# A new order for the work ahead of the main loop: tokens first, ScalarE centres the first tiles, VectorE makes all remainders

## Chip, cores and metric

The kernel runs on the eight cores of one Trainium2 chip, with no exchange between them. The metric is the device time of the slowest core, in microseconds (us): 881.75 is the median of three runs (881.45 to 883.68).

## What is computed

```python
x = query                                     # (8, 1024, 512)
x = x + attention(layernorm(x), in_proj_weight, out_proj_weight)   # 16 heads of 32, causal
x = x + ffn(layernorm(x))
# ffn: a gated recurrence over the leading axis of 8, then
# h = tanh(x @ wo.T + c_final @ uo.T + bo)
def layernorm(x): return (x - mean(x)) / sqrt(var(x) + 1e-5)
```

The change touches only the first layer normalisation of batches 0 and 1 and the preparation of the attention weights.

## The kernel before

**Work of a core.** Each core takes every eighth query token of each batch (128 queries), and all 1024 tokens of a batch as keys and values. Matrix products run in float16 with each operand split into a high and a low part (`PASSES`: high with high, high with low, low with high), so each tile that feeds TensorE is made twice: a copy into float16 (high), and what is left, tile minus copy, in float16 (low, "remainder").

**One written order.** `timeline()` (from L126) writes a list of steps, and each engine walks the same list and carries out what it has under a step's name. So each engine's queue is in the order of that list, and the DMA queue too: SyncE (SP) has stages of its own under the same names. Engines meet through semaphores. The list has the work ahead of the loop, then 32 groups (eight batches, four groups of four heads), each with eight units of scores, exponentials and values, with the projections of later groups and the normalisation of later batches in between, then the recurrence.

**Weights** (numbered 0: keys, 1: queries, 2: values, 3: out-projection, called w_o). For each, `weight_tops` takes the largest magnitude of each partition (VectorE, L1374), `weight_turn` turns it across partitions (TensorE L843, VectorE L1381), `weight_split` makes a power-of-two scale from it (VectorE, L1322 to L1395) and the high part (ScalarE), and `weight_low` the low part. Where `by_gpsimd(i)` holds (weights 0 and 3), ScalarE takes two passes, first scaling in place (L1012, L1014), and GpSimd makes the remainder (L1249). For the other two ScalarE takes one pass (L1016) and VectorE the remainder (L1408). w_o is loaded into the place of weight 0, once its remainder is done (L601).

**Tokens of batch 0.** Eight tiles of 128 tokens, two in one load (L561), in two halves. VectorE takes statistics (`token_stats`, L1331) and aggregates them (L1336); GpSimd adds epsilon and raises to -0.5 (`first_moments`, L1231, L1233). VectorE normalises a tile in place (`first_normalise`, L1351), ScalarE makes the high part (`first_high`, L1029), the remainder of even tiles is made by GpSimd (L1240) and of odd ones by VectorE (L1357). TensorE transposes both parts (`first_turn`, L778) and ScalarE (L1036) and VectorE (L1363) copy the result into `xn`, by turns. `keys(n, half, part)` projects keys of group n; the first half of the tokens is enough for `half` 0. Key remainders are `keys_low` (VectorE L1442), and after the second half SP copies the stacks by twelve DMAs (L641). `queries_low` does the same for the queries (L650).

**Batch 1** is normalised in the transposed layout: its moments go to DRAM (`moments_out`, L618) and come back spread over all partitions (`moments_in`, L626). Then for each of four chunks: centre (VectorE L1416 or GpSimd L1266), scale (VectorE L1423), high part (ScalarE L1044), remainder (GpSimd L1276 or VectorE L1432). The chunks start beside value tiles 6 and 7. `second_loads` loads chunks 2 and 3 and tokens of batch 2, and SP has this stage behind the query copies and two feed-forward pieces (`masks`).

**Up to the loop.** `values_in(0, t)` projects the values of tile t (TensorE L767, copy by ScalarE L1073, remainder by VectorE L1447). Between the tiles stand the first group's score maxima (`max_chunk`, TensorE L868 and L874, VectorE L1469 and L1472), then `max_parts` (VectorE splits the maxima, L1482 and L1483) and `max_rows` (TensorE L884). `scores(0, 0)` opens the loop.

**PSUM banks.** Products that are read once share three banks by turns (`work_uses`); the numbering follows the list. `take(use)` lets TensorE into a bank only when whoever read its last content (three uses back) is done. For keys this is the remainder (`k_done`), for a weight's maximum the reduction (`w_all`):

```python
stage, *at = FILLED_BY[use - WORK_BANKS]
if stage == "weight_turn":
    pe.wait_ge(w_all, at[0] + 1)
if stage == "keys":
    pe.wait_ge(k_done, 2 * at[0] + at[1] + 1)
```

Of the kernel before, what the change touches and what calls it, by code (L numbers as in the profile page):

```python
# [127 lines left out]
def timeline():  # L128
# [22 lines left out]
    add("constants")  # L151
    def first_tiles(half, *stages):
# [36 lines left out]
    keys(1, 1)  # L189
    add("token_stats", 1, 0)  # L190
    add("token_stats", 1, 1)
    add("keys_low", 1, 0)
    for t in range(TT):
# [14 lines left out]
        if t == 3:  # L208
            add("weight_split", 3)
            add("weight_low", 3)  # L210
# [136 lines left out]
def build(nc, a):  # L347
    with ExitStack() as ctx:
# [11 lines left out]
        def scratch(name, shape, dt):  # L360
# [43 lines left out]
        power = sb("power", [P, TT], F32)  # L404
        stats2 = sb("stats2", [P, 6], F32)
# [3 lines left out]
        top, all_top, floor, scale, inv = (sb(name, [P, 5], F32) for name in  # L409
                                           ("top", "all_top", "floor", "w_scale", "w_inv"))  # L410
        exp_scale, y_scale = sb("exp_scale", [P, 1], F32), sb("y_scale", [P, 1], F32)
        piece_tops = sb("piece_tops", [P, 2, FF // 2, EC], F32)
        ff_top, ff_all, ff_floor = (sb(name, [P, 1], F32) for name in ("ff_top", "ff_all", "ff_floor"))
# [58 lines left out]
        first_normed, first_high, first_low, first_turned = sem("first_normed"), sem("first_high"), slots("first_low"), slots("first_turned")  # L472
# [40 lines left out]
        def by_gpsimd(i):  # L513

            return i in (0, 3)
# [33 lines left out]
        def _(sp):  # L549
# [453 lines left out]
        def _(act):  # L1003
# [3 lines left out]
            def weight_split(r):  # L1007
                act.wait_ge(w_scaled, r + 1)
                for i in range(ROUNDS[r][0], min(ROUNDS[r][1], 4)):
                    if by_gpsimd(i):  # L1010

                        nc.scalar.activation(w_raw[i], w_raw[i], ACT.Copy, scale=scale[:, i:i + 1]).then_inc(w_in_place, 1)  # L1012
                        act.wait_ge(w_in_place, i // 3 + 1)
# [157 lines left out]
            run({"masks": masks, "first_high": first_high_, "first_copy": first_copy,  # L1171
# [7 lines left out]
        def _(pool):  # L1179
# [47 lines left out]
            def first_moments(half):  # L1227
                some = slice(half * TT // 2, (half + 1) * TT // 2)
                pool.wait_ge(var_done, half + 1)
                pool.wait_ge(made, MADE_FIRST)  # L1230
                nc.gpsimd.tensor_tensor(var_eps[:, some], token_moments[:, 1, some], eps[:, some], ALU.add).then_inc(eps_added, 1)  # L1231
                pool.wait_ge(eps_added, half + 1)
                nc.gpsimd.tensor_tensor(token_moments[:, 1, some], var_eps[:, some], power[:, some], ALU.pow).then_inc(moments_done, 1)  # L1233

            def first_low_(t):

                if t % 2:
                    return
                pool.wait_ge(first_high, t + 1)
                nc.gpsimd.tensor_tensor(first_parts[:, t, 1], xs_first[:, t], first_parts[:, t, 0], ALU.subtract  # L1240
                                        ).then_inc(first_low[0], 1)

            def weight_low(i):
                if by_gpsimd(i):
                    pool.wait_ge(w_high, i + 1)
                    if i:

                        pool.wait_ge(w_done, i)
                    nc.gpsimd.tensor_tensor(w_parts[i][:, 1], w_raw[i], w_parts[i][:, 0], ALU.subtract).then_inc(w_done, 1)  # L1249

            def token_moments_(b):
# [3 lines left out]
                pool.wait_ge(eps_added, b + 2)  # L1255
# [44 lines left out]
            run({"constants": constants, "first_moments": first_moments, "first_low": first_low_,  # L1300
# [7 lines left out]
        def _(dve):  # L1308
# [40 lines left out]
            def first_normalise(t):  # L1349
                dve.wait_ge(moments_done, t // (TT // 2) + 1)  # L1350
                nc.vector.tensor_scalar(xs_first[:, t], xs_first[:, t], token_moments[:, 0, t:t + 1], token_moments[:, 1, t:t + 1],  # L1351
                                        ALU.subtract, ALU.mult).then_inc(first_normed, 1)

            def first_low_(t):
                if t % 2:
# [29 lines left out]
            def weight_split(r):  # L1385
# [3 lines left out]
                power_of_two(floor[:, some], all_top[:, some], 1e-15)  # L1389
                after(nc.vector.tensor_scalar(inv[:, some], floor[:, some], 1.0 / W_TOP, None, ALU.mult))  # L1390
# [155 lines left out]
            def piece_scale():  # L1546
                dve.wait_ge(ff_reduced, 1)
                power_of_two(ff_floor[:, :], ff_all[:, :], 1e-15)
                after(nc.vector.tensor_scalar(ff_inv[:, :], ff_floor[:, :], 1.0 / FF_TOP, None, ALU.mult))
# [125 lines left out]
```

## Time and profile before

| what | value |
|---|---|
| median of three runs | 881.75 us (881.45 to 883.68) |
| the profiled execution's own time | 882.0 us |
| its span on core 1, the slowest | 880.2 us |
| spans of the eight cores | 868.3 to 880.2 us (core 7: 879.9) |
| TensorE busy | 747.3 us (85%) |
| VectorE busy | 572.4 us (65%) |
| ScalarE busy | 462.1 us (53%) |
| GpSimd busy | 381.0 us (43%) |

The span runs from the first to the last instruction of a core; the 1.8 us beside it lie around the program. Engines are PE (TensorE), DVE (VectorE), ACT (ScalarE), POOL (GpSimd) and SP (SyncE, which issues the DMAs). Busy time is a share of the whole span, so for this change only the first 100 us are of interest: what each engine does in them, and what it waits for.

### The profile page before, as it was taken

The page shows a single profiled execution, that of the slowest core. Times are in us where ns is not written, and L with a number is a line of the kernel's source. Part 1 is how long each engine was busy: PE and PEld are TensorE (multiplying, and loading weights), DVE is VectorE, ACT ScalarE, POOL GpSimd, SP SyncE. Part 2 cuts the span into 40 slices and gives each one's busy share as a digit, 9 for nine tenths or more (in the row PEclk, how much of TensorE's full clock was granted, in tenths as well). Part 3 has the DMA queues.
Part 4 walks back from the last instruction along what each step waited for, and adds up shares of the span by engine and source line. Part 5 has one row for each costly group of instructions (what it writes and reads, how often), then busy time and mean ns, then how long its engine had stood idle before and what let it go on. Part 6 is the DMA issues. An engine that isn't in the chain of part 4 may idle for free.

```text
span 880.2 us, 21001 instructions; the slowest of 8 cores (868.3 to 880.2 us)
## 1 busy us (share of the span) xinstructions
PE 747.3 (85%) x8242; PEld 476.0 (54%) x8242; DVE 572.4 (65%) x1220; ACT 462.1 (53%) x940; POOL 381.0 (43%) x374
## 2 busy tenths in 40 slices
PE   1576779798889999989898898899978998999992
PEld 0242345454446455544554454446544568999991
DVE  5785956984875888598668768665534525344347
ACT  3323546554655666666566766666746553233223
POOL 5425526754754575375446545752323330000002
PEclk9989899999999999999998999999999999999997
DMA  8636164555466465655664555534835600300002
GB/s 261 193 71 188 43 190 129 175 150 168 132 179 201 119 191 151 200 143 172 176 182 130 171 151 157 168 94 123 282 98 168 212 29 14 122 2 2 2 3 96
DMA packets 74658, 119.71 MB, mean 136 GB/s; under 512 B 26176, under 2 KB 37440, under 8 KB 72512
## 3 DMA queue, kind: packets, MB, share of 16 engines
q1 hardware_dynamic: 74560, 118.37, 45.7%
q8 instruction: 66, 1.08, 0.5%
q14 instruction: 32, 0.26, 0.1%
HBM read 75.28 MB, written 14.74 MB: 102 GB/s over the span
## 4 chain that ended last, share of the span: by engine, by line
PE 39%; SPq 17%; DVE 15%; DMA 11%; issue 8%; POOL 6%; ACT 3%; DVEq 0%; ACTq 0%; POOLq 0%
PE ps L767 31%; SPq L641 13%; DMA ks<-kstage 3%; POOL pt L1283 2%; PE ps L919 2%; DVE xt L1423 2%; DMA xt<-in_x_t 2%; SPq L650 2%; PE ps L901 2%; DMA piece<-in_w_ff 1%; POOL xn L1276 1%; DMA moments<-moments_dram 1%; PE ps L868 1%; POOL xt L1266 1%; PE ps L874 1%
## 5 line engine op out<-in xcount | busy, mean ns | idle before, releaser
L1283 POOL TENSOR_TENSOR pt<-p,pt 128x512 f16<-128x512 f32 (+7 forms) x256 | 204.4, 804 | 283.9 <-ACT p L1096 283.3
L767 PE MATMUL ps<-xn,w_in 128*128 128x512 f16 (+1 forms) x1152 | 219.9, 338 | 2.0 <-DVE xn L1363 1.8
L767 PE MATMUL ps<-w_in,xn 128*128 128x512 f16 x768 | 189.5, 386 | 0.9 <-DVE xn L1432 0.7
L1093 ACT ACTIVATE pt<-ps,exp_scale 128x512 f16<-128x512 f32 (+7 forms) x256 | 127.8, 499 | 93.6 <-PE ps L903 93.5
L767 PEld LDWEIGHTS ps<-xn,w_in 128*128 128x128 f16 x1152 | 90.4, 101 | 86.0 <-issue 24.3
L1096 ACT ACTIVATE p<-ps,exp_scale 128x512 f32<-128x512 f32 (+7 forms) x256 | 128.4, 502 | 2.8 <-POOL pt L1283 2.8
L919 PEld LDWEIGHTS ps<-v,pt 128*128 128x128 f16 x2048 | 95.6, 98 | 47.6 <-issue 4.0
L1472 DVE CUSTOM_DVE_ANT_0 unmaxed<-ps,mask_q,mx_from 128x512 bf16<-128x512 f32 x128 | 93.6, 748 | 40.8 <-PE ps L874 39.2
L767 PEld LDWEIGHTS ps<-w_in,xn 128*128 128x128 f16 x768 | 73.6, 99 | 79.0 <-issue 5.8
L919 PE MATMUL ps<-v,pt 128*128 128x65 f16 x2048 | 105.7, 194 | 0.7 <-POOL pt L1283 0.3
L1469 DVE CUSTOM_DVE_ANT_0 unmaxed<-ps,mask_q 128x512 bf16<-128x512 f32 x64 | 43.7, 685 | 70.1 <-PE ps L868 70.1
L901 PE MATMUL ps<-qs,ks 128*128 128x128 f16 (+7 forms) x1024 | 78.9, 197 | 9.2 <-ACT qs L1079 7.7
L1153 ACT ACTIVATE xs<-ps,gate_bias,gate_scale 128x128 f32<-128x128 f32 x96 | 37.0, 454 | 80.9 <-PE ps L767 80.9
L1073 ACT ACTIVATE v<-ps 128x512 f16<-128x512 f32 x64 | 39.2, 612 | 62.8 <-PE ps L767 62.8
L767 PE MATMUL ps<-kstage,w_in 128*128 128x128 f16 x1152 | 69.2, 221 | 0.0
L874 PE MATMUL ps<-ks,qs 96*128 96x512 f16 x128 | 49.8, 392 | 22.5 <-DVE mx_late L1469 12.5
L767 PE MATMUL ps<-v,xn 128*128 128x128 f16 x1152 | 68.4, 219 | 0.0
L767 PEld LDWEIGHTS ps<-kstage,w_in 128*128 128x128 f16 x1152 | 66.4, 99 | 0.2
L901 PEld LDWEIGHTS ps<-qs,ks 128*128 128x128 f16 x1024 | 52.7, 98 | 24.8 <-ACT qs L1079 20.2
L767 PEld LDWEIGHTS ps<-v,xn 128*128 128x128 f16 x1152 | 65.4, 98 | 0.2
L1266 POOL TENSOR_TENSOR xt<-xt,moments 128x1024 f32<-128x1024 f32 x25 | 59.8, 2392 | 10.0 <-DMA moments<-moments_dram 5.5
L1298 POOL TENSOR_TENSOR pt<-pt,xt 128x512 f32<-128x512 f32 x4 | 6.0, 1502 | 129.3 <-ACT xt L1169 129.3
(138 smaller groups left out, 1013.9 us busy)
## 6 DMA issues: line engine op xcount, KB each, us to landing
ks<-kstage SPq DMA_DIRECT2D x384, 64.0 KB, 2.0
piece<-in_w_ff SPq DMA_DIRECT2D x64, 256.0 KB, 4.2
xt<-in_x_t SPq DMA_DIRECT2D x26, 512.0 KB, 4.9
xs<-in_x_nat SPq DMA_DIRECT2D x24, 512.0 KB, 6.3
ff_dram<-piece_parts SPq DMA_DIRECT2D x32, 256.0 KB, 3.3
moments<-moments_dram SPq DMA_DIRECT2D x7, 1024.0 KB, 7.7
pt<-in_x_nat SPq DMA_DIRECT2D x8, 512.0 KB, 8.8
xn<-ff_dram SPq DMA_DIRECT2D x4, 1024.0 KB, 10.1
```

The costliest lines, as they stand in the source:

```text
L641: sp.dma_start(ks_v[r * D:(r + 1) * D, n % K_SLOTS, h], kstage_v[h * D:(h + 1) * D, l]).then_inc(k_stacked, 16)
L767: last = nc.tensor.matmul(out, lhs(x, e), rhs(y, e), start=start and e == 0 and k == 0, stop=stop and e == EC - 1 and k == len(PASSES) - 1 ...
L874: nc.tensor.matmul(ps[:, MAXB + count % 2, :], qs[0:3 * D, b % 2, g, h, :], ks_v[0:3 * D, n % K_SLOTS, h, 0:HALF], start=True, stop=True). ...
L901: nc.tensor.matmul(bank[:, h, 0:NQ - u * OWN], ks_v[:, n % K_SLOTS, h, u * P:(u + 1) * P], qs[:, b % 2, g, h, u * OWN:NQ], start=h == 0, s ...
L919: last = nc.tensor.matmul(bank[:, h], pt_v[:, u, l, h, :], v_v[:, b % 2, u, g * HG + h, :], start=(u, h, l) == (0, 0, 0), stop=(u, h, l) = ...
L1073: nc.scalar.activation(v_v[:, b % 2, t, :, 0:D], work(use).rearrange("p (h d) -> p h d", h=H), ACT.Copy).then_inc(v_high, 1)
L1093: nc.scalar.activation(pt_v[:, u, 0, :, u * OWN:NQ], bank, ACT.Exp, scale=exp_scale[:, 0:1])
L1096: nc.scalar.activation(p32[:, count % 2, :, 0:columns], bank, ACT.Exp, scale=exp_scale[:, 0:1]).then_inc(exp_done, 1)
L1266: nc.gpsimd.tensor_tensor(chunk_at(b, e), chunk_at(b, e), moments_v[:, 0], ALU.subtract).then_inc(centered, 1)
L1283: nc.gpsimd.tensor_tensor(pt_v[:, u, 1, :, u * OWN:NQ], p32[:, count % 2, :, 0:NQ - u * OWN], pt_v[:, u, 0, :, u * OWN:NQ], ALU.subtract). ...
L1469: nc.vector.tensor_tensor_reduce(unmaxed[:, count % 2], ps[:, MAXB + count % 2, :], mask_q[:, HALF:T], 1.0, MASKED, ALU.add, ALU.max, mx_l ...
L1472: nc.vector.tensor_tensor_reduce(unmaxed[:, count % 2], ps[:, MAXB + count % 2, :], mask_q[:, 0:HALF], 1.0, mx_from[:, h:h + 1], ALU.add, ...
```

## The change

The list ahead of the loop gets a new order, and some work changes its engine. The token pairs 0 and 1 are loaded ahead of weight 0. Normalising a tile of batch 0 is no longer one VectorE instruction: ScalarE subtracts the mean (Identity with a bias of minus the mean, which GpSimd makes in one more small instruction), and scales while it makes the high part; VectorE makes the remainders of all tiles, scaling in the same instruction. Weight 0 is handled as weights 1 and 2 are (one ScalarE pass, VectorE's remainder). The second half of the keys of group 0 goes ahead of weight 1, the queries ahead of the value weight (2), and the keys of group 1 around it. w_o's maximum is moved from beside the queries to after value tile 2, its split from after value tile 3 to after value tile 4. The power-of-two steps of a scale are one instruction shorter.

```diff
-    weights(0)
     add("token_stats", 0, 0)
     add("token_stats", 0, 1)
     add("first_moments", 0)
+    add("weight_tops", 0)
+    add("weight_turn", 0)
     add("token_stats", 0, 2)
-    first_tiles(0, "first_normalise", "first_high")
+    first_split(0)
+    add("weight_split", 0)
     first_tiles(0, "first_low")
+    first_tiles(0, "first_turn", "first_copy")
     add("weight_low", 0)
     add("token_stats", 0, 3)
     add("first_moments", 1)
-    first_tiles(0, "first_turn", "first_copy")
-    first_tiles(1, "first_normalise", "first_high")
     keys(0, 0)
+    first_split(1)
     first_tiles(1, "first_low")
     add("keys_low", 0, 0)
     first_tiles(1, "first_turn", "first_copy")
     add("fill_ones", 0)
+    keys(0, 1)
     weights(1)
     add("shift_rows", 1)
-    keys(0, 1)
     add("keys_low", 0, 1)
     add("weight_low", 1)
-    weights(2)
     add("queries", 0)
-    add("weight_tops", 3)
+    add("weight_tops", 2)
     add("queries_low", 0)
-    add("weight_turn", 3)
+    keys(1, 0)
+    add("weight_turn", 2)
+    add("weight_split", 2)
+    add("weight_low", 2)
     add("masks")
     add("second_loads")
-    add("weight_low", 2)
     add("shift_rows", 2)
-    keys(1, 0)
     keys(1, 1)
     add("token_stats", 1, 0)
+    add("keys_low", 1, 0)
     add("token_stats", 1, 1)
-    add("keys_low", 1, 0)
...
-        if t == 3:
+        if t == 2:
+            add("weight_tops", 3)
+            add("weight_turn", 3)
+        if t == 4:
             add("weight_split", 3)
             add("weight_low", 3)
...
-            return i in (0, 3)
+            return i == 3
...
             def first_loads():
+                load_tokens(0, 0)
+                load_tokens(0, 1)
                 sp.dma_start(w_raw[0], a["w_att"][0]).then_inc(w_loaded[0], 16)
-                for pair in range(TT // 2):
-                    load_tokens(0, pair)
+                load_tokens(0, 2)
+                load_tokens(0, 3)
...
+            def first_center(t):
+                act.wait_ge(moments_done, t // (TT // 2) + 1)
+                nc.scalar.activation(xs_first[:, t], xs_first[:, t], ACT.Identity, bias=minus_mean[:, t:t + 1]
+                                     ).then_inc(first_centered, 1)
+
             def first_high_(t):
-                act.wait_ge(first_normed, t + 1)
-                nc.scalar.activation(first_parts[:, t, 0], xs_first[:, t], ACT.Copy).then_inc(first_high, 1)
+                act.wait_ge(first_centered, t + 1)
+                nc.scalar.activation(first_parts[:, t, 0], xs_first[:, t], ACT.Copy, scale=token_moments[:, 1, t:t + 1]
+                                     ).then_inc(first_high, 1)
...
+                nc.gpsimd.tensor_scalar(minus_mean[:, some], token_moments[:, 0, some], -1.0, None, ALU.mult
+                                        ).then_inc(eps_added, 1)
...
-            def power_of_two(out, value, least):
-
-                after(nc.vector.tensor_scalar(out, value, least, None, ALU.max))
+            def power_of_two(out, value, least, times=1.0):
+
+                after(nc.vector.tensor_scalar(out, value, least, times, ALU.max, ALU.mult))
...
             def first_low_(t):
-                if t % 2:
-                    dve.wait_ge(first_high, t + 1)
-                    nc.vector.tensor_tensor(first_parts[:, t, 1], xs_first[:, t], first_parts[:, t, 0], ALU.subtract
-                                            ).then_inc(first_low[1], 1)
+                dve.wait_ge(first_high, t + 1)
+                nc.vector.scalar_tensor_tensor(first_parts[:, t, 1], xs_first[:, t], token_moments[:, 1, t:t + 1],
+                                               first_parts[:, t, 0], ALU.mult, ALU.subtract).then_inc(first_low[t % 2], 1)
```

`first_split(half)` lists, for four tiles, the centring of a tile ahead of the high part of the tile before it: centre 0, centre 1, high 0, centre 2, high 1, centre 3, high 2, high 3.

## Rows read from the trace of the kernel before

**Rows 1.** Chain of waits, core 1, toward the loop: start, length in us, what

```profile
65.97 9.57 DMA moments_dram<-token_moments
75.56 7.70 DMA moments<-moments_dram
...
84.60 3.25 DVE xt L1423
87.85 2.24 DVE mparts L1482
90.11 2.05 DVE mparts L1483
```

**Rows 2.** Timeline of TensorE: start, length, operation; in brackets idle time before and releaser

```profile
18.89 1.01 PE L778 MATMUL ps<-ident,v 128*128 128x128 f16 x8 [8.12 <-POOL v L1240]
...
27.98 4.64 PE L767 MATMUL ps<-xn,w_in 128*128 128x512 f16 x12 [1.77 <-DVE xn L1363]
...
38.40 4.44 PE L767 MATMUL ps<-xn,w_in 128*128 128x512 f16 x12
...
49.27 4.28 PE L767 MATMUL ps<-xn,w_in 128*128 128x128 f16 x48
...
58.67 8.24 PE L767 MATMUL ps<-w_in,xn 128*128 128x512 f16 x36
...
67.40 2.76 PE L767 MATMUL ps<-w_in,xn 128*128 128x512 f16 x12
...
92.30 0.27 PE L884 MATMUL ps<-ident,mparts 128*32 128x128 f16 x1 [10.90 <-DVE mparts L1483]
```

**Rows 3.** Timeline of the DMA queue (SP): the copies of the queries

```profile
54.93 7.60 SPq L650 DMA_DIRECT2D qs<-qstage  x12
```

**Rows 4.** Timeline of GpSimd

```profile
15.21 1.03 POOL L1233 TENSOR_TENSOR token_moments<-var_eps,power 128x4 f32<-128x4 f32 x1
...
20.00 4.50 POOL L1249 TENSOR_TENSOR w_in<-v,w_in 128x2048 f16<-128x2048 f32 x1
...
74.71 4.07 POOL L1249 TENSOR_TENSOR w_o<-v,w_o 128x2048 f16<-128x2048 f32 x1 [5.67 <-ACT w_o L1014]
83.39 3.38 POOL L1266 TENSOR_TENSOR xt<-xt,moments 128x1024 f32<-128x1024 f32 x1 [4.60 <-DMA moments<-moments_dram]
```

**Rows 5.** The tile pt: duration min/median/max in ns, of VectorE's remainders

```profile
L1357 DVE TENSOR_TENSOR v<-pt,v x4: 678/1638/4542, 18.9 to 32.3; 128x512 f16<-128x512 f32 x4
```

**Rows 6.** DMA issues from 1.1 to 2.3 us: count, size, median us to landing

```profile
pt<-in_x_nat SPq DMA_DIRECT2D x3, 512.0 KB, 9.3
```

**Rows 7.** Timeline of ScalarE

```profile
0.73 1.28 ACT L1012 ACT_TABLE_LOAD   x1 [0.73 <-PEq L1666]
...
11.89 2.00 ACT L1012 ACTIVATE v<-v,w_scale 128x2048 f32<-128x2048 f32 x1 [9.88 <-DVE w_scale L1395]
...
16.85 1.67 ACT L1029 ACTIVATE v<-pt 128x512 f16<-128x512 f32 x3 [1.01 <-DVE pt L1351]
...
70.20 0.61 ACT L1073 ACTIVATE v<-ps 128x512 f16<-128x512 f32 x1 [2.63 <-PE ps L767]
...
72.72 1.91 ACT L1014 ACTIVATE w_o<-v 128x2048 f16<-128x2048 f32 x1
```

**Rows 8.** Timeline of VectorE

```profile
8.07 2.29 DVE L1374 TENSOR_REDUCE top<-v 128x1 f32<-128x2048 f32 x1 [8.07 <-DMA v<-in_w_att]
...
11.32 0.15 DVE L1323 TENSOR_SCALAR floor<-floor 128x1 uint32<-128x1 uint32 x1
...
11.89 2.47 DVE L1331 BATCH_NORM_STATS2 stats<-pt 128x6 f32<-128x512 f32 x4
...
44.18 2.34 DVE L1408 SCALAR_TENSOR_TENSOR w_in<-v,w_scale,w_in 128x2048 f16<-128x2048 f32 x1
```

**Rows 9.** Timeline of GpSimd on core 7

```profile
73.24 4.07 POOL L1249 TENSOR_TENSOR w_o<-v,w_o 128x2048 f16<-128x2048 f32 x1 [5.67 <-ACT w_o L1014]
...
80.46 3.38 POOL L1266 TENSOR_TENSOR xt<-xt,moments 128x1024 f32<-128x1024 f32 x1 [3.14 <-DMA moments<-moments_dram]
```

More of the change, by code:

```diff
@@ L151, in timeline, with first_split @@
     add("constants")
+    def first_split(half):
+        first = half * TT // 2
+        add("first_center", first)
+        for t in range(first, first + TT // 2):
+            if t + 1 < first + TT // 2:
+                add("first_center", t + 1)
+            add("first_high", t)
     def first_tiles(half, *stages):
@@ L404, in build @@
         power = sb("power", [P, TT], F32)
+        minus_mean = sb("minus_mean", [P, TT], F32)
         stats2 = sb("stats2", [P, 6], F32)
@@ L408, in build @@
         rstd2 = sb("rstd2", [P, 1], F32)
-        top, all_top, floor, scale, inv = (sb(name, [P, 5], F32) for name in
-                                           ("top", "all_top", "floor", "w_scale", "w_inv"))
+        top, all_top, scale, inv = (sb(name, [P, 5], F32) for name in ("top", "all_top", "w_scale", "w_inv"))
         exp_scale, y_scale = sb("exp_scale", [P, 1], F32), sb("y_scale", [P, 1], F32)
         piece_tops = sb("piece_tops", [P, 2, FF // 2, EC], F32)
-        ff_top, ff_all, ff_floor = (sb(name, [P, 1], F32) for name in ("ff_top", "ff_all", "ff_floor"))
+        ff_top, ff_all = sb("ff_top", [P, 1], F32), sb("ff_all", [P, 1], F32)
         ff_inv = sb("ff_inv", [P, 1], F32)
@@ L1012, in weight_split @@
                         nc.scalar.activation(w_raw[i], w_raw[i], ACT.Copy, scale=scale[:, i:i + 1]).then_inc(w_in_place, 1)
-                        act.wait_ge(w_in_place, i // 3 + 1)
+                        act.wait_ge(w_in_place, 1)
                         nc.scalar.activation(w_parts[i][:, 0], w_raw[i], ACT.Copy).then_inc(w_high, 1)
@@ L1169, in output @@
                 nc.scalar.activation(h_out[:, b % 2], pre[:, b % 2], ACT.Tanh).then_inc(h_done, 1)
-            run({"masks": masks, "first_high": first_high_, "first_copy": first_copy,
+            run({"masks": masks, "first_center": first_center, "first_high": first_high_, "first_copy": first_copy,
                  "weight_split": weight_split, "chunk_high": chunk_high, "queries": queries, "keys": keys,
@@ L1230, in first_moments @@
                 pool.wait_ge(made, MADE_FIRST)
+                nc.gpsimd.tensor_scalar(minus_mean[:, some], token_moments[:, 0, some], -1.0, None, ALU.mult
+                                        ).then_inc(eps_added, 1)
                 nc.gpsimd.tensor_tensor(var_eps[:, some], token_moments[:, 1, some], eps[:, some], ALU.add).then_inc(eps_added, 1)
-                pool.wait_ge(eps_added, half + 1)
+                pool.wait_ge(eps_added, 2 * (half + 1))
                 nc.gpsimd.tensor_tensor(token_moments[:, 1, some], var_eps[:, some], power[:, some], ALU.pow).then_inc(moments_done, 1)
-            def first_low_(t):
-                if t % 2:
[L1238 to L1241, printed above, removed]
             def weight_low(i):
@@ L1245, in weight_low @@
                     pool.wait_ge(w_high, i + 1)
-                    if i:
-                        pool.wait_ge(w_done, i)
+                    pool.wait_ge(w_done, i)
                     nc.gpsimd.tensor_tensor(w_parts[i][:, 1], w_raw[i], w_parts[i][:, 0], ALU.subtract).then_inc(w_done, 1)
@@ L1254, in token_moments_ @@
                 nc.gpsimd.tensor_tensor(var_eps[:, :], token_moments[:, 1], eps[:, :], ALU.add).then_inc(eps_added, 1)
-                pool.wait_ge(eps_added, b + 2)
+                pool.wait_ge(eps_added, b + 4)
                 nc.gpsimd.tensor_tensor(token_moments[:, 1], var_eps[:, :], power[:, :], ALU.pow).then_inc(moments_done, 1)
@@ L1298, in output @@
                 nc.gpsimd.tensor_tensor(x1_all[:, b], x1_all[:, b], h_out[:, b % 2], ALU.add).then_inc(out_done[0], 1)
-            run({"constants": constants, "first_moments": first_moments, "first_low": first_low_,
+            run({"constants": constants, "first_moments": first_moments,
                  "fill_probabilities": fill_probabilities, "fill_ones": fill_ones, "weight_low": weight_low,
@@ L1388, in weight_split @@
                 some = slice(first, min(last, 4))
-                power_of_two(floor[:, some], all_top[:, some], 1e-15)
-                after(nc.vector.tensor_scalar(inv[:, some], floor[:, some], 1.0 / W_TOP, None, ALU.mult))
+                power_of_two(inv[:, some], all_top[:, some], 1e-15, 1.0 / W_TOP)
                 if last == 5:
@@ L1547, in piece_scale @@
                 dve.wait_ge(ff_reduced, 1)
-                power_of_two(ff_floor[:, :], ff_all[:, :], 1e-15)
-                after(nc.vector.tensor_scalar(ff_inv[:, :], ff_floor[:, :], 1.0 / FF_TOP, None, ALU.mult))
+                power_of_two(ff_inv[:, :], ff_all[:, :], 1e-15, 1.0 / FF_TOP)
                 for g in range(GATES):
@@ L1608, in output @@
                     add_residual(b)
-            run({"first_moments": first_moments, "first_normalise": first_normalise, "first_low": first_low_,
+            run({"first_moments": first_moments, "first_low": first_low_,
                  "first_copy": first_copy, "token_stats": token_stats, "token_moments": token_moments_,
```

7 lines of the change are left out of this document (1 added, 6 removed).

## The prediction

> **What bounds the kernel now.** A change to the work ahead of the loop can move the time only by moving the moment at which the loop starts, since all later work follows from it. So I read the chain of waits first. It runs over the second batch's moments: the store of the moments, issued at 65.97 us, takes 9.57, the load that spreads them 7.70, then VectorE centres and scales a chunk, splits the maxima in two instructions, and TensorE moves them [rows 1]. TensorE had stood idle for 10.90 us by then [rows 2]: value projections are not what the loop waits for, and up to that much delay of theirs is free, if nothing else hangs on them. The moments are issued late since SP first works off twelve copies of the queries (54.93 to 62.53), then six loads [rows 3].
>
> Second look, GpSimd's timeline. It made the remainder of the out-projection weight w_o, 74.71 to 78.78, and was idle when the moments landed; at 83.39 it began the first of two centrings [rows 4]. GpSimd is in order: whatever makes that remainder end after 83.39 delays its centrings, and the second batch's tiles with them.
>
> Third, VectorE beside GpSimd. A two-input subtraction (L1357, at its quickest 0.68) took 4.54 us beside GpSimd's remainder of weight 0 (4.50) [rows 4, 5]. The chain's VectorE steps of 3.25, 2.24 and 2.05 end with GpSimd's centrings and remainder in the same way. This is a hold of one engine by the other, not work.
>
> **The change, part by part**, worked forward on the profiled core 1. Times are the trace's clock; its own time is 882.0 (span 880.2 and 1.8 around it), 0.25 above the median of the runs, 881.75.
>
> *Loads.* The weight took 8.07 us to arrive and token pair 1 (issued at 1.65, 9.3 on the way [rows 6]) came at 10.95. Two pairs are as many bytes as the weight: they now land at about 8.05, the weight at about 10.95. Other loads stay where they are. A token load of the second batch waits for a pair of remainders, as before, earlier by some us; nothing waited for it.
>
> *First half.* Statistics of pair 1 end at 9.3, aggregation and GpSimd's power (1.03 [rows 4], now behind two small ones instead of one) give moments at 11.4 (16.24 before). ScalarE runs eight activations: before, three took 1.67, so one starts each 0.525. Each now has a per-partition operand; a 128x2048 activation took 2.00 with one and 1.91 without, so I add 0.09: eight end at 16.5 [rows 7]. VectorE takes the weight's maximum 10.95 to 13.3 (2.29), pair 2's statistics (two of four in 2.47) to 15.3 and the scale by 15.9; a small step is 0.15, 0.19 with its hand-over, and fusing saves one [rows 8]. ScalarE's single pass for weight 0 takes 16.5 to 18.5; the second, 1.91, is gone. Remainders of four tiles on VectorE: 0.59 (a quarter of the 2.34 of the same instruction on 2048 columns) to 0.69; four end at 18.5. Transposes go eight in 1.01 [rows 2]; the fourth tile's bank waits for ScalarE's copy of the first (19.5), and VectorE's last copy ends at 21.2. Weight 0's remainder is behind that, 2.34, to 23.55. First keys start at 23.6 instead of 27.98. Gone too are GpSimd's 4.50 and VectorE's hold beside it.
>
> *Second half: a new wait.* ScalarE's copy of these keys (28.3, after 4.64 of matmul) now stands ahead of its centrings of tiles 4 to 7; before, VectorE normalised during the matmuls. Eight activations, 0.615 apart, end at 33.85; remainder, keys remainder, then the third transposition (its bank holds the keys) and the fourth: the last copy ends at 37.9. The second half of the keys starts at 38.0 against 38.40. Of 4.4 us won, 0.4 are left.
>
> *Queries.* Keys end at 42.45; only then comes weight 1's turned maximum, its scale at 43.6, ScalarE 2.00 to 45.6, VectorE 2.34 to 48.0. Queries start at 48.05 against 49.27: 1.2 earlier. SP, with the same twelve copies in 7.60, is free 1.2 earlier, and so are the six loads, behind which the small store lands. The new moments' issue (VectorE's statistics of batch 1 are later, below; about 69) is still ahead of the loads' end. Moments land at 82.1 instead of 83.3.
>
> *Values.* The value weight now follows the queries. Queries end at 52.3, keys of group 1 at 55.05, maximum and scale at 56.2, ScalarE to 58.2, VectorE's remainder to 60.6. And banks: value tile 0 took the bank of a weight's maximum; now it takes that of group 1's keys, whose remainder stands behind two statistics, 62.5. TensorE, idle from 57.9, starts the values at 62.55 instead of 58.67. Twelve 512-column matmuls took 4.64 and 4.44 after idling, and 2.76 in a run [rows 2]: 0.37 to 0.39 and 0.23 each, where 512 columns are 0.43 at 1.2 GHz and 0.21 at 2.4. I take 4.5 for tile 0. Tiles 1 and 2 end at 69.8 and 72.55. VectorE reads w_o's maximum (2.29) only after tile 1's remainder, to 73.5; it's turned at 73.9 after 1.3 of idle TensorE, which runs four maxima and tiles 3 and 4 to 80.75.
>
> *w_o.* Its split is moved from after tile 3 to after tile 4. ScalarE's copy of tile 4 (0.61 [rows 7]) ends at 81.4; two passes, 2.00 and 1.91, to 85.3; GpSimd 4.07, to 89.4. GpSimd's first centring thus starts at 89.4, not 83.39: **6.0 later**. VectorE's tile-5 remainder waits for ScalarE to about 86.5, and its own centring is held to 89.4; then the pattern of rows 1 repeats, and the maxima are moved 6.0 later too. Both roads into the loop run through that one instruction.
>
> Hidden: shorter power-of-two steps, GpSimd's row shift and fill (GpSimd idle), the later value tiles (the last ends at 89.6, and TensorE moves the maxima at 98.3).
>
> *Identity.* The trace of before has Copy but no Identity on ScalarE. Its bounds are nothing and one table load of 1.28 [rows 7], which would delay the moments' use and hence, in the worst case, everything; I take nothing, as Copy ran in whatever table was loaded, and keep 1.3 for the upper end. By the Trainium skill (ScalarE: Activation LUTs, Table sets: the hidden batching unit) cheap functions such as identity are in every set, so no load would come; no row here shows it, and the sum by it is the same 6.0, against 7.3 by the upper bound.
>
> **Sum**: 882.0 + 6.0 = 888.0 for the profile, 887.7 as a median. Since the delay is measured from a centring that waited for a DMA, cores with quicker moments lose more: core 7 started w_o's remainder 1.5 earlier (73.24) but its centring 2.9 earlier (80.46) [rows 9], so it loses 7.4 and may be the slowest. Against that, my chain has some thirty hand-overs in series and any overlap that I missed shortens it. I keep 887.5.
>
> **Rivals.** *Values keep up (no change; not slower).* Decides: w_o's remainder on GpSimd must end by 83.4 instead of 89.4. If TensorE stays at its upper clock (-1.8), the value weight's remainder is in time for tile 0 (-1.9) and w_o's maximum doesn't stall it (-1.3), 5.0 are back: a median of 882.8, in the band. For it: these three are my least certain waits. Against: rows 2 show each restart after idling slow, and the bank order is fixed.
> *Moments decide (faster).* If in addition the front is 2 us or more quicker than worked out (ScalarE's chain overlapping the keys' matmul, tokens landing sooner than the bytes suggest), the remainder of w_o ends before the moments, and the loop starts with them: 82.1 less 2 and more, 3.2 or more early, 878.6. For it: the chain of waits names the moments today, and 4.4 us are won before the second half loses them. Against: it needs 7.3 us in all.
> *More delay.* Identity's load, or core 7: 7.4 to 8.7 later, 889.2 to 890.5.
> *The hold is absent for a centring.* Then the maxima are split by 87.5, and the scores start early; but GpSimd's centrings are still 6.0 late, and the loop stops at the first value projection of batch 1, 11 us later. The end is near the forecast, 886 to 888.
>
> **How the numbers follow.** Forecast and the missing hold 0.58, more delay 0.10 (these are slower), values keep up 0.17, moments decide 0.15. Of this kernel a measurement can tell 0.3% (2.6 us) from no change; all but a sliver of the cases follow that line. Slower 0.68, same 0.17, faster 0.15. The range reaches from 879.3, into the faster case, to 890.5.
>
> **What would show it.** In the profile after: moments power done near 11.4; first keys near 23.6; ScalarE idle before its fifth centring on the keys' matmul; queries near 48; TensorE idle some 4 us before the first value tile, released by VectorE's keys remainder; w_o's remainder on GpSimd at 85 and its first centring straight behind it, waiting for no DMA. If that centring waits for the moments' load, the forecast is wrong, and the time is at or under that of before. If the row of the maxima (L884 before) comes before 92.3, it's wrong too.

## The result, and the profile after

The kernel after took 889.64 us (median of four runs, 888.44 to 892.81), the kernel before 882.71 in the same four rounds. The ratio is **1.0081, with an interval of 1.0047 to 1.0115: slower**, by about 7.1 us (4.1 to 10.2). The profiled execution took 892.81 us; its span of 891.0 is core 7's. Over all eight cores the mean span went from 874.3 to 880.7, 6.4 more. One core in one execution says little here: core 1, on which the forecast was worked, was the slowest of before at 880.2 and the quickest of the change at 870.1, though its loop starts 5.5 later. So means over cores are used below. The ratios and mean spans leave out disturbed runs (before's 919.84 among them), and of the two experiments whose profiled run was disturbed, e1 and e7, only the first 125 us and the granted clock are used.

The page after, its span and busy times:

```profile
span 891.0 us, 20996 instructions; the slowest of 8 cores (870.1 to 891.0 us)
...
PE 751.8 (84%) x8242; PEld 478.5 (54%) x8242; DVE 573.9 (64%) x1212; ACT 465.8 (52%) x947; POOL 370.9 (42%) x371
```

Busy times hardly differ from the table of before, so the 7 us are waiting, not work. TensorE's timeline after, core 7 (start, length, operation; idle time before and releaser):

```profile
23.87 5.28 PE L784 MATMUL ps<-xn,w_in 128*128 128x512 f16 x12 [3.09 <-DVE w_in L1416]
...
38.93 4.66 PE L784 MATMUL ps<-xn,w_in 128*128 128x512 f16 x12 [0.88 <-DVE xn L1372]
...
49.06 7.32 PE L784 MATMUL ps<-xn,w_in 128*128 128x128 f16 x60 [5.42 <-issue]
...
63.66 9.43 PE L784 MATMUL ps<-w_in,xn 128*128 128x512 f16 x36 [4.63 <-DVE kstage L1450]
74.28 0.27 PE L860 MATMUL ps<-identb,top 128*128 128x128 bf16 x2 [1.19 <-DVE top L1383]
...
98.43 0.26 PE L901 MATMUL ps<-ident,mparts 128*32 128x128 f16 x1 [9.39 <-DVE mparts L1491]
```

These answer to [rows 2]. The first keys came 4 us earlier, the second half of the keys no earlier, the values 5 us later, and the maxima 6 us later than core 1's of before. The 4.63 of idle time ahead of the first value tile ended, as forecast, with VectorE's remainder of the keys (L1450), and w_o's maximum cost 1.19.

ScalarE after, core 7:

```profile
0.73 1.28 ACT L1046 ACT_TABLE_LOAD   x1 [0.73 <-PEq L1673]
11.05 1.33 ACT L1046 ACTIVATE pt<-pt,minus_mean 128x512 f32<-128x512 f32 x2 [9.04 <-POOL token_moments L1258]
...
29.18 0.60 ACT L1083 ACTIVATE kstage<-ps 128x512 f16<-128x512 f32 x1 [8.20 <-PE ps L784]
29.67 1.32 ACT L1046 ACTIVATE pt<-pt,minus_mean 128x512 f32<-128x512 f32 x2
...
83.56 1.91 ACT L1031 ACTIVATE w_o<-v 128x2048 f16<-128x2048 f32 x1
```

The keys' copy at 29.18 ended 8.20 us of idle time, and only behind it did ScalarE centre the fifth tile (29.67), whose moments had been there since 27.0: the forecast's new wait. Identity brought no second table load.

GpSimd after, core 7:

```profile
85.55 4.07 POOL L1264 TENSOR_TENSOR w_o<-v,w_o 128x2048 f16<-128x2048 f32 x1 [12.20 <-ACT w_o L1031]
89.58 3.32 POOL L1281 TENSOR_TENSOR xt<-xt,moments 128x1024 f32<-128x1024 f32 x1
```

In [rows 4, 9] the centring waited for a DMA. Here it waits for nothing: it starts as w_o's remainder ends, at 89.58, where core 7's before stood at 80.46. The chain of waits toward the loop (start, length, what) has no moments in it any more:

```profile
83.56 1.91 ACT w_o L1031
...
86.61 4.09 DVE xt L1424
...
90.73 3.25 DVE xt L1431
93.98 2.24 DVE mparts L1490
...
96.24 2.05 DVE mparts L1491
...
98.43 0.26 PE ps L901
```

Against [rows 1], the two DMAs are gone and VectorE's centring, 4.09, is new. Its length is not its own work (the same line took 1.21 at 99.94): GpSimd's remainder ends at 89.62, and the centring 1.08 later, at 90.70. By the Trainium skill (SBUF — State Buffer, Who interferes with whom) a VectorE instruction with two SBUF inputs contends with a GpSimd instruction that reads SBUF, and whoever issues first has the shared pair for its whole length. The trace agrees for the three that have two such inputs: 4.09, 3.25 and 2.05, each held until one GpSimd instruction ended. The 2.24 has one input, and was held too.

### The profile page after: what moved, and what is told of

The parts are those of the page before. It is cut to its first block, busy times and chain, and to the rows that moved or that the text cites. A ratio compares the mean times of both kernels' runs of the same rounds, so it can differ in the third digit from the quotient of the medians.

```text
span 891.0 us, 20996 instructions; the slowest of 8 cores (870.1 to 891.0 us)
## 1 busy us (share of the span) xinstructions
PE 751.8 (84%) x8242; PEld 478.5 (54%) x8242; DVE 573.9 (64%) x1212; ACT 465.8 (52%) x947; POOL 370.9 (42%) x371
## 3 DMA queue, kind: packets, MB, share of 16 engines
q8 instruction: 66, 1.08, 0.5%
## 4 chain that ended last, share of the span: by engine, by line
PE 36%; SPq 20%; DVE 16%; DMA 10%; issue 9%; POOL 5%; ACT 3%; DVEq 0%; ACTq 0%; POOLq 0%
PE ps L784 29%; SPq L658 17%; DMA ks<-kstage 3%; DMA piece<-in_w_ff 3%; POOL pt L1298 2%; DVE xt L1431 2%; PE ps L936 2%; DVE kstage L1450 1%; DVE mx_from L1474 1%; PE ps L885 1%; PE ps L795 1%; DMA v<-in_w_att 1%; DVE mx_from L1475 1%; PE ps L918 1%; PE ps L891 1%
## 5 line engine op out<-in xcount | busy, mean ns | idle before, releaser
L784 PE MATMUL ps<-xn,w_in 128*128 128x512 f16 (+1 forms) x1152 | 223.1, 341 | 9.4 <-issue 5.4
L1083 ACT ACTIVATE kstage<-ps 128x512 f16<-128x512 f32 x64 | 38.3, 598 | 59.5 <-DMA ks<-kstage 29.6
```

The source lines that it names most:

```text
L784: last = nc.tensor.matmul(out, lhs(x, e), rhs(y, e), start=start and e == 0 and k == 0, stop=stop and e == EC - 1 and k == len(PASSES) - 1 ...
```

## The experiments

Two theories stood at first. The forecast's: the loop's start decides the time, and w_o's remainder on GpSimd decides that start. Its rival: something else in the new order costs the time (the new front, or the queries and keys ahead of the value weight). (The title's "all remainders" holds for batch 0's tiles and weights 0 to 2; w_o's, and some of batch 1's, stay on GpSimd.) The table gives every kernel's shifts against before, means over the eight cores of each profile, in us. "Centring" is GpSimd's first of batch 1, "maxima" the move that opens the loop (L884 before), "batch 1" the first value projection of batch 1's tokens, "group 2" the move of the second group's maxima. Before, these stand at 81.0, 89.9, 100.8 and 112.2. "Span" is the mean core span, over the timed runs against before's on the same chip (for the change itself, four runs against the profile of before). Shifts are differences of means rounded to 0.1. e1 to e4 ran on one chip, e5 to e8 on a second, e9 to e11 on a third, e12 on a fourth.

"Upper" needs a word. In the timed runs the cores fall into two groups by their mean granted TensorE clock, near 0.93 and near 0.96. In the profiles a core near 0.93 is one that was granted a flat 0.81 for some 160 us around the start of the loop (see the section on the hardware). "Upper" is the span again, of the cores above 0.945 alone, with the share of cores below; it rests on only 6 to 8 readings in e3, e5, e6 and e8.

| kernel | centring | maxima | batch 1 | group 2 | span | upper (cores below) | ratio (interval) |
|---|---|---|---|---|---|---|---|
| the change | +8.3 | +8.3 | +8.3 | +8.3 | +6.4 | +6.3 (2 of 32) | 1.0081 (1.0047 to 1.0115) |
| e1 split after tile 3 | +5.3 | +3.5 | +5.4 | +7.2 | +6.6 | +2.2 (64 of 88) | 1.0073 (1.0045 to 1.0101) |
| e2 w_o on VectorE | -1.2 | +1.8 | +3.6 | +5.5 | +5.9 | +1.1 (66 of 80) | 1.0073 (1.0044 to 1.0102) |
| e3 centres ahead of keys | +7.0 | +7.0 | +7.0 | +8.4 | +11.1 | +5.5 (32 of 40) | 1.0134 (1.0084 to 1.0184) |
| e4 before, w_o later | +1.4 | +1.4 | +1.4 | +1.4 | +2.5 | +2.2 (4 of 80) | 1.0040 (1.0008 to 1.0072) |
| e5 the change, other chip | +8.5 | +8.4 | +8.4 | +9.5 | +11.7 | +7.6 (24 of 32) | 1.0176 (1.0116 to 1.0236) |
| e6 = e2 and e3 | -0.9 | +1.5 | +3.1 | +5.1 | +4.9 | +0.4 (56 of 64) | 1.0062 (1.0017 to 1.0106) |
| e7 new front, old order | +2.7 | +2.5 | +2.7 | +3.5 | +4.7 | +4.7 (16 of 40) | 1.0046 (0.9996 to 1.0097) |
| e8 old front, new order | +5.3 | +5.3 | +5.3 | +6.8 | +7.8 | +5.0 (18 of 24) | 1.0102 (1.0040 to 1.0164) |
| e9 the change, maxima first | +7.7 | -1.8 | +6.7 | +6.9 | +7.1 | +6.8 (6 of 80) | 1.0070 (1.0044 to 1.0096) |
| e10 before, maxima first | 0.0 | -9.8 | -1.0 | -0.5 | -1.6 | -1.6 (0 of 88) | 0.9987 (0.9960 to 1.0013) |
| e11 e8, VectorE, maxima first | -6.1 | -3.1 | -1.5 | -0.6 | -1.3 | -2.1 (14 of 88) | 0.9993 (0.9966 to 1.0021) |
| e12 before, VectorE, maxima first | -1.9 | -5.6 | -2.2 | -1.6 | -2.7 | -2.6 (0 of 96) | 0.9983 (0.9954 to 1.0012) |

**w_o's split one tile earlier**, in the kernel after.

```diff
-        if t == 4:
+        if t == 3:
             add("weight_split", 3)
             add("weight_low", 3)
```

> The changed kernel, with w_o's split and remainder back after value tile 3. Theory A (the loop starts when GpSimd has w_o's remainder behind it): ScalarE begins the split about 3.0 us earlier (after tile 3's copy, 78.4 instead of 81.5), so the remainder starts near 82.5 and GpSimd's first centring and the maxima come 2.9 earlier (mean of the cores 95.3 instead of 98.2); ratio to before 1.005. Theory B (the late value tiles decide, wherever w_o is): the maxima stay at 98 and the ratio at 1.008.

The centring came 3.0 and the maxima 4.8 earlier than in the change, as the forecast's theory says of the loop's start. The time over all cores did not follow: +6.6 stands where that theory has some 3.5. But 64 of e1's 88 cores ran at the lower clock, and the others stand at +2.2, so this run does not speak against the theory.

**w_o's remainder on VectorE**, in the kernel after.

```diff
-            return i == 3
+            return False
```

> The changed kernel, with w_o handled like the other weights: one pass on ScalarE, remainder on VectorE, nothing on GpSimd. Theory A: GpSimd is free when the moments land (82.3 to 84.7), its first centring waits for them again, VectorE reaches its own near 87, and the maxima are moved at 92 to 94 instead of 98.2; 4 to 6 us less than the changed kernel, ratio to before 1.002 to 1.004. Theory B: 2.3 us more on VectorE ahead of the maxima, so 98 or later and a ratio of 1.008 or more.

GpSimd's centrings on core 0, then VectorE's own work:

```profile
81.52 2.36 POOL L1281 TENSOR_TENSOR xt<-xt,moments 128x1024 f32<-128x1024 f32 x1 [8.96 <-DMA moments<-moments_dram]
83.84 2.35 POOL L1281 TENSOR_TENSOR v<-v,moments 128x1024 f32<-128x1024 f32 x1
```

```profile
83.96 4.38 DVE L1416 SCALAR_TENSOR_TENSOR w_o<-v,w_scale,w_o 128x2048 f16<-128x2048 f32 x1 [2.36 <-ACT w_o L1033]
...
90.80 1.21 DVE L1424 TENSOR_TENSOR xt<-xt,moments 128x1024 f32<-128x1024 f32 x1
...
93.18 0.17 DVE L1490 TENSOR_SCALAR mparts<-mxall 128x4 f16<-128x4 f32 x1
```

GpSimd is free and waits for the moments again. VectorE has become the road: it waited 2.36 for ScalarE's pass, was held for 4.38 where [rows 8] have 2.34, and its own centring came only at 90.80. The instruction was taken from one in-order queue and put at the head of another. The split of the maxima is 0.17 when GpSimd does not hold it, 2.24 when it does. Of the time, +5.9 over all cores is +1.1 on those at the upper clock, where the change has +6.3.

**ScalarE's second centrings ahead of the keys' copy**, in the kernel after; and, on a second chip, this with the edit above.

```diff
-    keys(0, 0)
     first_split(1)
+    keys(0, 0)
```

> The changed kernel, with ScalarE's centrings of tiles 4 to 7 listed ahead of its copy of the first keys. If ScalarE's wait for the keys' matmul is what eats the gain of the first half, the second half of the keys starts 2.5 us earlier (36.4 instead of 38.9) and everything behind it moves with it: queries, values, w_o, maxima at 95.7; ratio to before 1.005. If not, the maxima stay at 98.

> The changed kernel with ScalarE's centrings ahead of its keys copy (e3) and w_o's remainder on VectorE (e2). By theory A the start of the loop is the moments' again: they land some 2 earlier than in e2 (77 to 78), the maxima are moved at 89 to 90, as in before. If the start alone decides, the ratio is 1.000; if the flat stretch of 0.81 comes as well (theory C), the mean clock is 0.94 and the ratio 1.004 to 1.006.

The queries started at 46.1 in both (means), against 48.9 in the change and 47.9 in the change on the second chip: the copy's wait is worth some 2 us. It is not what the loop waits for, since e3's maxima are still 7.0 late, and its time was no better (1.0134). w_o's remainder is: against the change on the same chip (e5), e6, which has both edits, has a span 6.8 shorter over all cores and 7.2 shorter on those at the upper clock, with the maxima 6.9 earlier.

**w_o's late place alone**, in the kernel before.

```diff
-    add("weight_tops", 3)
     add("queries_low", 0)
-    add("weight_turn", 3)
...
-        if t == 3:
+        if t == 2:
+            add("weight_tops", 3)
+            add("weight_turn", 3)
+        if t == 4:
             add("weight_split", 3)
```

> The kernel before, with w_o's maximum after value tile 2 and its split and remainder after value tile 4, as in the change, and nothing else. Theory A: w_o's remainder starts 3 to 4 us later than in before (mean 74.0), at 77 to 78, and ends at 81 to 82, which is about when the moments land (centring at 78.1 to 83.4, mean 81.0): cores with late moments lose nothing, those with early ones 2 to 4, the mean of the maxima 0.5 to 2; ratio 1.000 to 1.002. Theory B' (the position of w_o in the list costs by itself): the whole 7 us, ratio 1.008.

All four marks moved by the same 1.4, and the time by 0.4%. So the place alone makes the loop late, but only by a sixth of the change's 8.3. The rest needs value tiles that are late themselves: their mean start is 57.8 here and 63.4 in the change.

**The change again, its front alone, its order alone**, on a second chip. e5 is the change untouched. e7 is the change with the order of before from the second half of the keys on. e8 is the kernel before with that part of the change's order:

```diff
     add("fill_ones", 0)
+    keys(0, 1)
     weights(1)
     add("shift_rows", 1)
-    keys(0, 1)
...
-    weights(2)
     add("queries", 0)
-    add("weight_tops", 3)
+    add("weight_tops", 2)
...
-        if t == 3:
+        if t == 2:
+            add("weight_tops", 3)
+            add("weight_turn", 3)
+        if t == 4:
```

> The changed kernel itself, on the same chip as the experiments around it. In e1, e2 and e3 six to eight cores were granted a flat 0.81 of the clock from some 72 to 232 us, in before and e4 not; the fast runs had a mean clock of 0.937 to 0.943 against 0.963. Theory C (the new order of the weights brings this stretch, beside the later start): it shows here too, mean clock near 0.94, and the ratio is 1.010 to 1.014. Rival (it belongs to a chip or a moment): mean clock 0.955 to 0.96 and a ratio of 1.008.

> The front of the change alone (tokens first, ScalarE centres, VectorE makes the remainders, weight 0 in one pass), and behind it before's order of weights, keys, queries and w_o. Sum by the rows: keys 0.4 earlier to 0.5 later than in before, w_o's remainder starts at 74 to 75 and ends before the moments: maxima at 89 to 91, the time of before, ratio 0.998 to 1.002. By theory C the clock stays at 0.96 if the order of the weights brings the stretch of 0.81; if it's the front, it goes to 0.94.

> The other part alone: before's front, and the change's order of weights, keys, queries and w_o. Theory A: w_o's remainder at 84 to 86, GpSimd's centring behind it, maxima at 97 to 99, ratio 1.008 or, with the stretch of 0.81 (theory C: mean clock 0.94), 1.012. If the loss needs the new front, the maxima stay near 90 and the ratio at 1.000.

The order alone brought the queries from 48.2 to 43.5, the new front alone put them at 51.6, and both together at 47.9 (means). TensorE with the order alone, core 0:

```profile
34.84 2.75 PE L770 MATMUL ps<-xn,w_in 128*128 128x512 f16 x12 [0.88 <-DVE xn L1366]
...
43.26 7.49 PE L770 MATMUL ps<-xn,w_in 128*128 128x128 f16 x60 [5.61 <-issue]
```

With the new front alone, core 0:

```profile
40.85 5.09 PE L781 MATMUL ps<-xn,w_in 128*128 128x512 f16 x12
...
52.38 4.49 PE L781 MATMUL ps<-xn,w_in 128*128 128x128 f16 x48
```

The second half of the keys starts at 34.84 with the old front and takes 2.75, 0.23 for 512 columns, at a granted clock of 1.00, the upper of the two levels (34.84 to 37.50). In the change (core 7) it starts at 38.93 and takes 4.66, 0.39 each, at a granted clock of 0.57, near the lower level (38.93 to 43.50): TensorE had idled 3.39, 0.23 and 1.39 around the transposes of that half, and 0.88 behind them. With the old front its idle time there is 0.52 and 0.88. So the new front, which wins 3.1 us at the first keys (27.0 to 23.9), costs 4.4 at the queries. And the order, which wins 4.7 there, puts w_o's remainder so late that the maxima lose 5.3. Not all of the 5.3 is the order's: six of e8's cores were granted 0.81 already from about 53 us, and e8 took 23.7 from its first value tile to w_o's remainder, where the change took 21.9. Neither half pays: 1.0046, whose interval touches 1, and 1.0102.

Over all cores the times spoke against the first half of the forecast's theory: the maxima of e1 and e2 stood 3.5 and 1.8 late, the times 6.6 and 5.9. As "upper" shows (+2.2 and +1.1), most of this was the clock, and it was no evidence. It led all the same to a theory that the next two runs test: batch 1's tiles decide, not the loop's start. Neither run's profile has the flat 0.81. The maxima are split behind value tile 6; two kernels move that step to before the centring.

```diff
-        if t == 6:
+        if t == 5:
             add("max_parts", 0)
```

> The changed kernel, with the split of the maxima (max_parts) listed after value tile 5, ahead of batch 1's centrings. It takes one of the two roads into the loop off w_o's remainder. The forecast said that both run through it: the maxima are then moved right behind value tile 7 (89 to 90 instead of 98), the scores start some 8 earlier, and TensorE stops at the first value projection of batch 1, whose tiles are still made at the old time. If so, a wait of 4 to 6 us for VectorE's chunk remainder appears there, and 3 to 5 of the 8 us are won: ratio to before 1.003 to 1.012 (by the clock granted). Rival: the maxima alone hold the loop: all 8 are won, and no new wait appears.

> The kernel before, with the same single move of max_parts. The maxima are moved behind value tile 7, at 80 to 82 instead of 89.9 (mean of the cores). The tiles of batch 1 still wait for the moments at 81. If the tiles are the second road, 3 to 5 us of the 9 remain as a gain, ratio 0.994 to 0.997; if the maxima alone hold the loop, 0.990; if the loop's start decides nothing, 1.000.

In e9 the maxima moved 10.1 us earlier than in the change (98.2 to 88.1), and won 1.6 at batch 1 and 1.4 at group 2. TensorE, then ScalarE, on e9's slowest core:

```profile
88.63 0.23 PE L901 MATMUL ps<-ident,mparts 128*32 128x128 f16 x1
...
95.90 0.61 PE L918 MATMUL ps<-qs,ks 128*128 128x128 f16 x4 [5.64 <-ACT qs L1102]
```

```profile
93.67 1.06 ACT L1067 ACTIVATE xn<-xt 128x1024 f16<-128x1024 f32 x1 [6.92 <-DVE xt L1431]
...
95.26 0.59 ACT L1102 ACTIVATE qs<-ps 32x512 f16<-32x512 f32 x1
```

The maxima were there at 88.9, but ScalarE's copy of them stands in its queue behind batch 1's first high part, which waited 6.92 for VectorE's scaling, held by GpSimd. In e10 the scores start 5.0 earlier than before (92.7 to 87.7, means), and still group 2 won only 0.5. VectorE on core 7, e10:

```profile
81.42 1.23 DVE L1416 TENSOR_TENSOR xt<-xt,moments 128x1024 f32<-128x1024 f32 x1 [2.92 <-DMA moments<-moments_dram]
...
86.45 2.76 DVE L1423 TENSOR_TENSOR xt<-xt,moments 128x1024 f32<-128x1024 f32 x1
89.14 3.14 DVE L1416 TENSOR_TENSOR v<-v,moments 128x1024 f32<-128x1024 f32 x1
...
96.28 1.21 DVE L1423 TENSOR_TENSOR v<-v,moments 128x1024 f32<-128x1024 f32 x1
```

and the same core before:

```profile
89.75 1.21 DVE L1423 TENSOR_TENSOR xt<-xt,moments 128x1024 f32<-128x1024 f32 x1
90.88 1.21 DVE L1416 TENSOR_TENSOR v<-v,moments 128x1024 f32<-128x1024 f32 x1
...
96.41 1.21 DVE L1423 TENSOR_TENSOR v<-v,moments 128x1024 f32<-128x1024 f32 x1
```

Scaling and centring start earlier in e10 but are held for 2.76 and 3.14; the last scaling is at 96.28 against 96.41. Core 7's moments landed 1.0 later in e10 (GpSimd's centring at 81.46 against 80.46), and that much of the tie is theirs; over all cores batch 1 won 1.0. The hold that fell on the maxima now falls on the tiles. The slot of the maxima was nearly free.

**Two attempts at a better kernel.** e11 is e8 with w_o's remainder on VectorE and the maxima first; e12 is the kernel before with the same two edits:

```diff
-            return i in (0, 3)
+            return False
...
-        if t == 6:
+        if t == 5:
             add("max_parts", 0)
```

> The kernel before with three edits: the change's order of weights, keys, queries and w_o (as e8), all weight remainders on VectorE (as e2, weight 0 too), and max_parts after value tile 5 (as e10). Queries start at 42 to 43, moments land near 76, no remainder on GpSimd is in their way: centrings at 76 to 78 instead of 81, the maxima are moved behind value tile 7 near 83. If the tiles of batch 1 set the pace, they are 3 to 4 earlier than in e10: ratio 0.990 to 0.995 at an equal clock, and 0.004 more if the stretch of 0.81 comes with this order of weights.

> The kernel before in its own order, with all weight remainders on VectorE (one ScalarE pass each) and max_parts after value tile 5 (e10). In e11 VectorE's remainder for weight 0 brought the first keys to 25.3 from 27.1 and freed VectorE of GpSimd's 4.5 us hold; here everything behind, the moments too, comes 1.5 to 2 earlier, with before's clock (0.963), since the order of weights is before's. The second group's maxima (112.2 in before, 111.7 in e10) at 110, ratio 0.994 to 0.998. Rival: VectorE, with 2.3 us more for w_o between the value tiles, becomes the bound there: 112 and 1.000.

e11 has the earliest queries of all (42.1), the earliest value tiles but one, and GpSimd's centring 6.1 earlier; of that, 1.5 are left at batch 1, since VectorE carries the rest. 0.9993 and 0.9983 both have 1 in their intervals. Neither beats the kernel before by more than these runs can tell; both intervals lie below the change's.

## Why the prediction was right, and where not

**Loads, first half.** Forecast 23.6 for the first keys, measured 23.52 on the forecast's core 1; GpSimd's power was done at 11.0 on core 7 against 11.4. Right.

**Second half: a new wait.** Forecast 38.0, measured 38.52 on core 1, with ScalarE's idle time ahead of the fifth centring. Right on core 1 (over the eight cores it came 1.1 later than before, 38.8 against 37.7), and its value was measured apart: 2 us at the queries. The other part of the front's loss, the keys' matmul at the lower clock, was in the sum too (4.45 taken).

**Queries.** Forecast 48.05 on core 1, measured 48.56. "1.2 earlier" was mis-sized: 0.7 there, and over the eight cores the queries came 0.7 later, because core 1 had been one of the late ones before. The moments were to land at 82.1 and landed at 83.2. That cost nothing, since nothing waited for them.

**Values, w_o.** Forecast 62.55 for the first tile, measured 63.09; w_o's remainder 85.3, measured 84.96; GpSimd's centring 89.4, measured 88.98, directly behind it; maxima 98.3, measured 97.83. Right on core 1, each within 0.6. For core 7 the forecast had the centring lose 7.4; it lost 9.1, since w_o's remainder there began at 85.55, no earlier than on core 1, while before it had been 1.5 earlier. The mean over all cores is 8.3, not 6.0: core 1 of before, from which the 6.0 was taken, had moments at 83.3, where the mean was 80.8. Here the term was mis-sized by the choice of the core; the forecast named the direction under "core 7" and took only part of it. The time lost was 7.1 (4.1 to 10.2) where 6.0 stood in the sum.

**Identity.** Priced at nothing: the one table load is at 0.73. Right.

**What bounds the kernel.** This step said that the change can move the time only through the moment at which the loop starts. The runs refute it. e10 starts the scores 5.0 earlier and gives 0.9987; e9 has its maxima 1.8 before those of before (its scores 2.7 after) and gives 1.0070. The one mark that fits all thirteen kernels is that of batch 1's tiles: it agrees with the span at the upper clock within 3.2 us, while the maxima's is off by 8.6 and 8.2 in e9 and e10. In e1, e2 and e6 the maxima's fits better (off by 1.3, 0.7 and 1.1, against 3.2, 2.5 and 2.7), and why is open. Where w_o's remainder is on GpSimd, the batch 1 mark moved with GpSimd's first centring one for one (8.3 with 8.3; 5.4 with 5.3; 1.4, 2.7, 5.3, 7.0 and 8.4 with 1.4, 2.7, 5.3, 7.0 and 8.5; within 1.0 in e9 and e10). The forecast's sentence "both roads into the loop run through that one instruction" saved it: in the change both marks move by the same 8.3, so the wrong road gave the right size. That is luck in part: the instruction was rightly named, the reason why it sets the time was half of it.

**Rivals.** *Values keep up* and *moments decide* are out: tile 0 had to wait 4.63, and the centring waits for no DMA. *More delay*: the size lies between the forecast and this, by way of core 7, not by a table load. *The hold is absent for a centring*: it was present (4.09), but its claim that the end would then be near the forecast is what e9 tested by other means, with 1.0070 beside 1.0081.

e1 and e2 also lost time between batch 1 and group 2 (5.4 to 7.2, 3.6 to 5.5), which no order explains; the next section has the clock.

## What the runs showed of the hardware

The hold goes both ways: GpSimd's centring took 2.36 with VectorE idle (e2, core 0) and 3.32 where VectorE's had come first (the change, core 7, at 89.58).

TensorE's granted clock stood at 0.81, falling lower only after idle stretches, on all cores of e1, e3, e6 and e8, on six of e2 and of e5, on four of e7 and on two of e11 (0 and 1), and on none of before, the change on its first chip, e4, e9, e10 and e12. It began between 52 and 74 us, on two cores of e1 at about 21. On 44 of these 50 cores it ended 159 to 163 us after it began, so at about 232 where it began near 70; on four cores of e8 it lasted 211, on those two of e1 some 225. Busy times in two stretches of e2 (busy time and count of PE, PEld, DVE, ACT, POOL; then granted clock, DMA share, GB/s), core 1:

```profile
66.00:232.00 166.00, 158.19 (x1218) 80.89 (x1217) 116.57 (x238) 84.07 (x164) 88.41 (x75) 0.80 0.49 141
232.00:860.00 628.00, 577.65 (x6855) 384.10 (x6852) 404.02 (x904) 350.93 (x743) 258.40 (x267) 0.99 0.44 131
```

and core 2:

```profile
66.00:232.00 166.00, 145.10 (x1302) 78.39 (x1301) 124.58 (x258) 88.96 (x175) 96.11 (x80) 0.97 0.53 153
232.00:860.00 628.00, 575.63 (x6772) 382.45 (x6770) 391.57 (x889) 345.40 (x732) 250.60 (x261) 0.98 0.43 129
```

Core 1 carried out 11 ScalarE instructions fewer under the flat clock and 11 more after it, and ended at 872.3 against 873.6. From batch 1 to group 2 two cores of e5 without it took 11.44 us, the six with it 12.9: 1.4 us, the size of the loss in e1 and e2 (1.8 and 1.9). By the Trainium skill (TensorE: Matmul & The Clock Gate, Seeing it yourself) a peak-current limiter takes a whole die to 13/16 of 2.4 GHz once a third core on it runs dense matmuls, and holds it while the load lasts. The level agrees (0.81). The rest does not, in these traces: in e2 cores 2 and 3 had 0.97 and 0.97 from 74 to 232 us, beside 0.81 and 0.79 on cores 0 and 1 of their die, e11 has the same pairs apart, and the level ended with the matmuls going on.

What it costs can be read from the timed runs, by the cores' two groups. Where both stood in one run, the cores at the lower clock ended later, in the mean by 6.5 us in e1 (nine runs), 6.0 in e2 (seven), 7.3 in e3 (three), 8.0 in e5 (four), 5.9 in e6 (four), 5.4 in e11 (seven), 3.9 in e7 (three) and 5.0 in before on e5's chip (twelve). Single runs scatter (0.9 to 10.9 in e1; the profiled run of e2 has 0.2), and no run set the clock, so this is a comparison and not an experiment. The spans of e1, e2 and e6 lose 4.4, 4.8 and 4.5 between all cores and the upper ones.

What brings it is in part the order and in part the chip. On one chip 64 of 88 cores had it in e1 and 66 of 80 in e2, but 4 of 80 in e4 and 10 of 216 in before; yet the change itself had it on 2 of 32 on its first chip and on 24 of 32 on e5's, where before had it on 43 of 104. Which part of the order does it **stays open**.

## What to carry to other kernels

Where work is split over in-order engines, follow the instruction that most queues run through, here a 4 us remainder on GpSimd, and place it by when its input is ready, not by where the list has room. The chain that opens a loop may have slack in the wait behind it: move that start alone once (two lines here) before the gain or loss is read from it. Before two kernels are compared, read the clock that each core was granted: here it hid 4 to 5 us of what e1 and e2 had won. And take a shift from the mean of all cores, since one core's wait for a DMA (83.3 against a mean of 80.8) hid two of the eight microseconds.
